# One zero-padded strip of 64 rows a head for the attention scores, and the last stage's weight splits and routing rearranged, in a four-block transformer kernel on eight cores

**Trace summary.** One profiled execution on the slowest core, in us unless ns is written; L12 is line 12 of the kernel. 1 busy time (PEld: TensorE's weight loads), 2 busy tenths in 40 slices (PEclk: granted clock), 3 DMA queues, 4 the chain that ended last, 5 costly groups with the idle time before them and its releaser, 6 DMA issues. The chain is left out here.

```text
span 390.5 us, 7498 instructions; the slowest of 8 cores (385.7 to 390.5 us)
## 1 busy us (share of the span) xinstructions
PE 333.9 (86%) x2827; PEld 273.8 (70%) x2827; DVE 214.6 (55%) x489; ACT 187.2 (48%) x427; POOL 145.9 (37%) x82
## 2 busy tenths in 40 slices
PE   0888986697599999999999378999998849699996
PEld 0444755465499888888888246987876738699996
DVE  3477774625836343354541357774345427878863
ACT  2276753222356656457663174554243416366441
POOL 2100060300387595677882057533200002646600
PEclk9999999555599999999999758999588957899999
DMA  5598600680038999999998035440000004133000
GB/s 141 145 321 274 227 2 0 206 285 1 0 111 160 262 288 286 310 297 315 318 293 292 3 111 163 161 163 2 0 2 0 3 0 164 51 132 142 3 2 24
DMA packets 37035, 55.24 MB, mean 141 GB/s; under 512 B 2666, under 2 KB 27656, under 8 KB 36872
## 3 DMA queue, kind: packets, MB, share of 16 engines
q1 hardware_dynamic: 36472, 54.53, 46.1%
q10 hardware_dynamic: 528, 0.24, 0.3%
HBM read 53.38 MB, written 0.23 MB: 137 GB/s over the span
## 5 line engine op out<-in xcount | busy, mean ns | idle before, releaser
L775 POOL TENSOR_TENSOR w_first<-w_staged,w_first 128x1024 f16<-128x1024 f32 x32 | 71.4, 2252 | 56.9 <-ACT w_first L766 56.9
L1353 POOL TENSOR_TENSOR m_split<-w_staged,m_split 128x1024 f16<-128x1024 f32 x24 | 51.1, 2140 | 46.4 <-ACT m_split L1346 23.3
L1283 PE MATMUL ex_yb<-w_second,ex_h 128*128 128x256 f32 x256 | 59.1, 384 | 0.3 <-DVE ex_yf L1174 0.2
L1283 PEld LDWEIGHTS ex_yb<-w_second,ex_h 128*128 128x128 f32 x256 | 47.4, 190 | 6.4 <-issue 0.5
L1271 PE MATMUL ex_hid<-ex_xT,w_first 128*128 128x128 f16 x768 | 47.6, 224 | 1.2 <-ACT ex_xT L1215 0.8
L1271 PEld LDWEIGHTS ex_hid<-ex_xT,w_first 128*128 128x128 f16 x768 | 45.0, 100 | 4.0 <-issue 3.1
L1228 ACT ACTIVATE ex_h<-ex_hid,b 128x128 f32<-128x128 f32 x128 | 36.1, 374 | 11.5 <-PE ex_hid L1271 11.5
L766 DVE CAST w_first<-w_staged 128x1024 f16<-128x1024 f32 x15 | 16.1, 1080 | 28.3 <-DMA w_staged<-in_w 24.0
L1179 DVE SCALAR_TENSOR_TENSOR ex_y<-ex_yf,ex_slot_gate,ex_y 128x256 f16<-128x256 f32 x16 | 25.4, 1589 | 9.3 <-ACT ex_y L1242 9.3
L2070 PE MATMUL ex_z<-hT,m_split 128*128 128x224 f16 x192 | 25.4, 271 | 3.8 <-DVE ex_p L1996 3.8
L2001 DVE TENSOR_TENSOR ex_split<-ex_p,ex_split 128x224 f16<-128x224 f32 x32 | 26.3, 822 | 0.2 <-ACT ex_split L2043 0.2
(11 more groups left out here) (333 smaller groups left out, 598.6 us busy)
## 6 DMA issues: line engine op xcount, KB each, us to landing
w_staged<-in_w SPq DMA_DIRECT2D x16, 1024.0 KB, 15.8
w_second<-in_w SPq DMA_DIRECT2D x16, 1024.0 KB, 14.5
w_staged<-in_m_w SPq DMA_DIRECT2D x24, 512.0 KB, 6.0
b<-in_b SPq DMA_DIRECT2D x1, 2048.0 KB, 12.4
xa_wl<-in_w0l SPq DMA_DIRECT2D x1, 768.0 KB, 12.6
k<-khi SPq DMA_DIRECT2D x16, 46.9 KB, 7.3
ctx<-in_ctx SPq DMA_DIRECT2D x2, 281.2 KB
rows<-in_rows SPq DMA_DIRECT2D x1, 544.5 KB, 18.2
```

The costliest lines, as they stand in the source:

```text
L775: eng.tensor_tensor(core.w_first[:, e % RING, 1, at], core.w_staged[:, e % STAGES, at], core.w_first[:, e % RING, 0, at], ALU.subtract).th ...
L1283: last = pe.matmul(yb[0:SLOTS, 0:D], h[:, e % 2, f, :], core.w_second[:, e % RING, f * D:(f + 1) * D], start=(f == 0), stop=(f == FC - 1))
L1353: eng.tensor_tensor(core.m_split[e][:, 1, n, :], core.m_staged[:, e % M_STAGED, n, :], core.m_split[e][:, 0, n, :], ALU.subtract).then_inc ...
```

**Old kernel.**

| what | value |
|---|---|
| time, median of 3 runs | 390.41 us (389.53 to 406.32) |
| the profiled execution: time, span of its slowest core | 392.3 us, 390.5 us |
| TensorE busy, weight loads | 333.9 us (86%), 273.8 us (70%) |
| VectorE, ScalarE, GpSimd busy | 214.6, 187.2, 145.9 us |
| mean granted TensorE clock, slowest core | 0.891 |
| 244 to 252 us: TensorE, VectorE, ScalarE busy | 8.00, 5.86, 4.69 us |
| the 32 maxima of `cmax` on VectorE (L1590) | 17.1 us, 545 ns each |
| casts of weight pieces on ScalarE (L1346), subtractions on GpSimd (L1353) | 1048 and 2140 ns each |
| granted clock, 276 to 284 us; 284 to 288 us | 0.50; 0.86 |
| 310 to 320 us: TensorE busy | 5.48 us |

**Task.**

```python
x = x + tanh(g_xattn[0]) * L0_xattn(ctx, LN(x), mask)       # 4 heads of 64
x = x + tanh(g_ffn[0])   * L0_ffn(LN(x))                    # 16 experts, Sinkhorn routing
x = x + tanh(g_xattn[1]) * L1_xattn(LN(x), ctx, ctx)        # 16 heads of 16, 112 queries, 375 keys
x = x + tanh(g_ffn[1])   * L1_ffn(LN(x))

def L1_xattn(query, key, value):
    q, k, v = query @ Wq + bq, key @ Wk + bk, value @ Wv + bv      # per head of 16
    attn = softmax(einsum('bhqd,bhkd->bhqk', q, k) * 16 ** -0.5)
    return einsum('bhqk,bhkd->bqhd', attn, v) @ Wo + bo

def L1_ffn(x):
    h = x + causal_self_attention(rmsnorm(x, attn_norm_w))          # 16 heads of 16, rotary
    t = rmsnorm(h, ffn_norm_w)
    topv, topi = top_k(softmax(t @ router_w), 2)                    # 8 experts
    combine = topv / sum(topv), at topi
    ye = (silu(t @ w1[e]) * (t @ w3[e])) @ w2[e]                    # for all e, 256 -> 512 -> 256
    return h + sum_e combine[e] * ye
```

**Change tried.** All score terms of a head now stand in one strip of 64 rows (48 rows of terms, one row for the maximum, the rest filler that meets zeros), and two heads share 128 rows. The turned queries `q1T` and `q2T` are kept in zeroed buffers so that a head's 112 columns hold only its own 64 rows; a score block becomes four products of 112 columns, one a head, with 128 rows each, and the transposes go by pairs of heads and half batch entries. The maxima run three groups ahead; turning with the maxima waits for eight of them. A third array of keys falls away; the remaining one is filled first. The weights of a fifth expert are split in the stage at (three more casts and subtractions); the remaining nine subtractions of ex1 go to VectorE, two after each expert. The routing choice is spread over the first five products, its exponential is a power on GpSimd, the residual update moves into the stage at, and the table of Silu is loaded there.

```diff
-M_PIECES = {"at": range(0, 3 * 4), "ex1": range(3 * 4, 3 * E1)}
+M_PIECES = {"at": range(0, 3 * 5), "ex1": range(3 * 5, 3 * E1)}
+M_LOW_BY = ["pool" if j in M_PIECES["at"] else "dve" for j in range(3 * E1)]
...
-DIAGONAL = 128 + PAD
+STRIP = 128 // 2
+TERMS = 3 * HD1
...
-    core.q1, core.q2 = (keep(n, [S, B, H1 // HG, HG * DIAGONAL], F16) for n in ("q1", "q2"))
+    core.q = keep("q", [S, B, H1 // 2, 2 * STRIP], F16)
+    core.q1T, core.q2T = (keep(n, [128, 2, 2, H1 // 4, S], F16) for n in ("q1T", "q2T"))
...
-        core.k1, core.k2 = (keep(n, [128, B, H1 // HG, C], F16) for n in ("k1", "k2"))
+        core.k = keep("k", [128, B, H1 // 2, C], F16)
...
-        first, second = slice(i * PAD, i * PAD + HD1), slice(i * PAD + HD1, (i + 1) * PAD)
-        for odd in range(2):
-            of = slice((HG * odd + i) * HD1, (HG * odd + i + 1) * HD1)
-            for to, at, half in ((self.core.k1, first, self.khi), (self.core.k1, second, self.klo), (self.core.k2, first, self.khi)):
-                sp.dma_start(to[at, :, odd:H1 // HG:2, :], half[of, :, :, :]).then_inc(self.core.k_moved, 16)
+        for h in (2 * i, 2 * i + 1):
+            of, pairs = slice(h * HD1, (h + 1) * HD1), slice(h // 2, H1 // 2, H1 // 2 // DC)
+            for n, half in enumerate((self.khi, self.klo, self.khi)):
+                first = h % 2 * STRIP + n * HD1
+                sp.dma_start(self.core.k[first:first + HD1, :, pairs, :], half[of, :, :, :]).then_inc(self.core.k_moved, 16)
...
-                pool.memset(core.k2[:], 1.0).then_inc(prep.k2_filled, 1)
+                pool.memset(core.k[:], 1.0).then_inc(prep.k_filled, 1)
...
+def wait_low(core, eng, n):
+
+    for by in ("pool", "dve"):
+        after(eng, core.m_low[by], M_LOW_BY[:n].count(by))
+
+
 def mixture_low(core, eng, j):
 
     e, n = divmod(j, 3)
     eng.wait_ge(core.m_high, j + 1)
     eng.tensor_tensor(core.m_split[e][:, 1, n, :], core.m_staged[:, e % M_STAGED, n, :], core.m_split[e][:, 0, n, :],
-                      ALU.subtract).then_inc(core.m_low, 1)
+                      ALU.subtract).then_inc(core.m_low[M_LOW_BY[j]], 1)
...
+    def turned(half, what):
+
+        return [(what, half // 2, half % 2)] if 0 <= half < 2 * B else []
+
+    order = [("cx", 0, 0), ("cx", 1, 0), ("cq", 0, 0), ("cq1T", 0, 0)]
+    order += [e for i in range(HG) for e in of(0, "cmax", HG, i)] + of(1, "cmax", HG, 0) + of(1, "cmax", HG, 1) + [("cq1T", 0, 1)]
+    order += of(1, "cmax", HG, 2) + of(1, "cmax", HG, 3) + of(2, "cmax", HG, 0) + [("cq2T", 0, 0)] + of(2, "cmax", HG, 1)
     for g in range(len(groups) + 1):
-        order += of(g, "cst", CT, 0) + of(g + 2, "cmax", HG, 0) + of(g + 1, "cq2T")
-        order += fill.get((g, 0), []) + of(g, "cst", CT, 1) + of(g + 2, "cmax", HG, 1)
-        order += fill.get((g, 1), []) + of(g, "cst", CT, 2)
-        order += of(g - 1, "cpv", HG, 0) + of(g + 2, "cmax", HG, 2) + of(g - 1, "cpv", HG, 1)
-        order += fill.get((g, 2), []) + of(g + 2, "cmax", HG, 3) + of(g - 1, "cpv", HG, 2)
-        order += of(g + 3, "cq1T") + of(g - 1, "cpv", HG, 3) + fill.get((g, 3), [])
+        odd = g % 2
+        order += of(g, "cst", CT, 0) + (of(2, "cmax", HG, 2) if g == 0 else []) + of(g + 3, "cmax", HG, 0) * (g > 0)
+        order += fill.get((g, 0), []) + of(g, "cst", CT, 1) + (of(2, "cmax", HG, 3) if g == 0 else []) + of(g + 3, "cmax", HG, 1) * (g > 0)
+        order += turned((g + 1) // 2, "cq2T") * odd + fill.get((g, 1), []) + of(g, "cst", CT, 2)
+        order += (of(3, "cmax", HG, 0) + of(3, "cmax", HG, 1)) * (g == 0)
+        order += of(g - 1, "cpv", HG, 0) + of(g + 3, "cmax", HG, 2) + of(g - 1, "cpv", HG, 1) + fill.get((g, 2), [])
+        order += of(g + 3, "cmax", HG, 3) + of(g - 1, "cpv", HG, 2) + turned(g // 2 + 2, "cq1T") * (1 - odd)
+        order += of(g - 1, "cpv", HG, 3) + fill.get((g, 3), [])
...
+    order += [("sst", 0, 0), ("sxr", 1, 0), ("smax", 0, 3), ("sst", 0, 1), ("sx", 1, 0), ("sq2T", 0, 1), ("spv", 0, 0), ("sst", 0, 2),
+              ("sqk", 1, 0), ("spv", 0, 1), ("sst", 0, 3), ("sturn", 1, 0), ("spv", 0, 2), ("spv", 0, 3), ("shalf", 1, 0),
+              ("sout", 0, 0), ("sq1T", 1, 0), ("skT", 1, 0), ("shT", 0, 0), ("smax", 1, 0), ("smax", 1, 1), ("skT", 1, 1),
+              ("sq1T", 1, 1), ("sv", 1, 0), ("sq2T", 1, 0), ("smax", 1, 2), ("sst", 1, 0), ("smax", 1, 3), ("sst", 1, 1),
...
-                 ("cst", 1, 5): 1, ("cst", 1, 8): 1}
+                 ("cst", 1, 5): 1, ("cst", 1, 8): 1, ("cst", 1, 11): 1, ("sst", 0, 1): 1, ("sst", 0, 3): 1}
 M_LOWS_AFTER = {("cq1T", 0, 0): 4, ("cst", 0, 2): 2, ("cst", 0, 5): 1, ("cst", 0, 8): 1, ("cst", 0, 11): 1, ("cst", 1, 2): 1,
-                ("sxr", 0, 0): 1, ("shalf", 0, 0): 1}
-
-
+                ("sxr", 0, 0): 1, ("shalf", 0, 0): 1, ("shalf", 1, 0): 3}
...
+        def query(qT, n, h):
+
+            return qT[:, n % 2, h % 2, h // 2 % NC, :]
+
+        def strips(qT, n, bank, rows):
+
+            for odd in range(2):
+                of = slice(odd * STRIP, odd * STRIP + rows)
+                yield qT[of, n % 2, odd, :, :].rearrange("p c s -> p (c s)"), bank[:].bitcast(F16)[of, 0:W]
+
+        def head(c, i):
+
+            return H1 // 2 * (c // 2) + 2 * i + c % 2
...
                         dve.wait_ge(q1T_written, n)
-                        after(dve, st_written, CT * (n - 4))
-                        dve.tensor_copy(q1T[:, n % 4, :], bank_of("cq1T", b, j)[:].bitcast(F16)[:, 0:W]).then_inc(q1T_ready, 1)
+                        after(dve, max_written, 2 * HG * (n - 2))
+                        for to, of in strips(q1T, n, bank_of("cq1T", b, j), TERMS):
+                            dve.tensor_copy(to, of).then_inc(q1T_ready, 1)
                     if what == "cq2T":
                         n = at("cq2T", b, j)
                         dve.wait_ge(q2T_written, n)
-                        after(dve, st_written, CT * (n - 4))
-                        dve.tensor_copy(q2T[:, n % 4, :], bank_of("cq2T", b, j)[:].bitcast(F16)[:, 0:W]).then_inc(q2T_ready, 1)
+                        after(dve, st_written, 2 * CT * (n - 2))
+                        for to, of in strips(q2T, n, bank_of("cq2T", b, j), TERMS + 1):
+                            dve.tensor_copy(to, of).then_inc(q2T_ready, 1)
                     if what == "cmax":
                         dve.wait_ge(max_written, at("cmax", b, j))
...
-                        dve.tensor_tensor(k_places(b, 0)[:, :, HD1:PAD], qk[:, b, 1, :, :], k_places(b, 0)[:, :, 0:HD1],
-                                          ALU.subtract).then_inc(sk1_ready, 1)
+                        dve.tensor_tensor(places(kk, b)[:, :, HD1:2 * HD1], qk[:, b, 1, :, :], places(kk, b)[:, :, 0:HD1],
+                                          ALU.subtract).then_inc(sk_ready, 1)
                         dve.wait_ge(sq1_ready, n)
-                        dve.wait_ge(q2T_written, at("cq2T", b, NC - 1))
-                        dve.tensor_tensor(diagonal(q2, b)[:, :, 0:HD1], qk[:, b, 0, :, :], diagonal(q1, b)[:, :, 0:HD1],
+                        dve.tensor_tensor(third(q, b), qk[:, b, 0, :, :], places(q, b)[:, :, 0:HD1],
...
+                        dve.scalar_tensor_tensor(out=core.x[:, b, :], in0=core.base[:, b, :], scalar=core.gate[0:S, 3:4],
+                                                 in1=core.x[:, b, :], op0=ALU.mult, op1=ALU.add)
...
-                        act.activation(k_places(b, 0)[:, :, 0:HD1], qk[:, b, 1, :, :], ACT.Copy).then_inc(khi_ready, 1)
-                        act.activation(diagonal(q1, b).rearrange("p h (two d) -> p h two d", two=2),
-                                       widen(qk[:, b, 0, :, :], 2, 2), ACT.Copy).then_inc(sq1_ready, 1)
-                        act.activation(k_places(b, 1)[:, :, 0:HD1], qk[:, b, 1, :, :], ACT.Copy).then_inc(sk2_ready, 1)
+                        act.activation(places(kk, b)[:, :, 0:TERMS].rearrange("p h (z d) -> p h z d", z=3)[:, :, 0:3:2, :],
+                                       widen(qk[:, b, 1, :, :], 2, 2), ACT.Copy).then_inc(khi_ready, 1)
+                        act.wait_ge(q2T_written, at("cq2T", b, 1))
+                        act.activation(first_two(q, b), widen(qk[:, b, 0, :, :], 2, 2), ACT.Copy).then_inc(sq1_ready, 1)
...
+                        if n == B * NC:
+                            act.preload_act_table_set("silu_and_others")
...
-                            pe.wait_ge(m_ready, at("cmax", b, j * HG + HG - 1))
-                        for i in range(HG):
-                            last = pe.transpose(bank[:].bitcast(F16)[:, i * S:(i + 1) * S],
-                                                own_block((q1, q2)[what == "cq2T"], b, j, i), idh)
+                            pe.wait_ge(m_ready, at("cmax", b, 2 * HG * (j + 1) - 1))
+                        for i in range(NC):
+                            last = pe.transpose(bank[:].bitcast(F16)[:, i * S:(i + 1) * S], q[:, b, NC * j + i, :], idh)
                         last.then_inc((q1T_written, q2T_written)[what == "cq2T"], 1)
```

(127 more changed lines are left out.)

118 lines of the change are left out of this document (54 added, 64 removed).

**Forecast.** The prediction took TensorE to set the pace where the change acts. From 390.4 us it subtracted 5 us net for the attention and 6 us for the last stage, giving 379.4 us, range 373.5 to 385.5 us.

**Outcome.** The edit cost 4.9% of the run time.

The change made the kernel slower. The ratio of the time after to the time before is 1.049, with a 95% interval of 1.046 to 1.053; two runs each took 408.9 and 409.5 us against 389.5 and 390.4 us. The forecast was 379.4 us.

A forecast was written before the change was run, and what follows sets the result against it.

The forecast's parts named there:

- What bounds the stage: Middle of the first attention: TensorE sets the pace, busy 8.00 of 8.00 us, so shorter TensorE work comes off almost whole.
- The work removed: Attention: TensorE work falls by 9 us together, from score blocks, transposes and causal blocks.
- scores 4.3: Attention: a score block goes from 0.38 to 0.20 us; 24 blocks give back 4.3 us.
- turns 3.2: Attention: 64 of 128 transposes go, at about 0.05 us each, saving 3.2 us.
- causal blocks 1.5: Attention: eight causal blocks lose a 448-column product each, saving 1.5 us.
- What that is worth: Attention: the 9 us come off the end, less what is given back, net 5 us.
- 4 us given back: Attention: 2.2 us for the later first turn, 2 us for self-attention's short waits, serial tail, added casts and subtractions.
- Its strongest way to the other side: Attention gaps halve the clock beyond 10 us, VectorE's subtractions delay products: about 388 us; chance within 2% 0.21.
- The later start: Attention start: first turn with maxima waits for eight reductions instead of four, some 2.2 us before the first exponential.
- The last stage: Last stage: 3.8 us TensorE wait, 1.3 us at low clock and about 1 of small stalls go: 6 us.

**Why the prediction was wrong.**

The main cause: in the changed kernel TensorE runs the cross attention at half clock. From 240 to 280 us its granted clock is 0.54 instead of 0.94, and over the attention stage that costs 41.4 us instead of 13.5, while the work, counted at full clock, fell from 70.1 to 61.6 us. Two things that came with the strips took part in it. The columns of one 448-column product in each of 24 score blocks are gone; put back as overwritten products, they brought the clock to 1.00 between 250 and 260 us in all cores, and the attention stage fell from 114.4 to 121.8 us to 102.2 to 109.7 us although nothing but work was added. And the start has more gaps, as eight maxima come before the first turn with them: all eight cores lose the clock there, 3.4 us after it was raised, and six of them do not get it back for 47.8 us. With products added to every score block or to the first six, wide or narrow, no core fell so early. That the gaps are what makes the early fall is likely and not shown, as the added products bring columns too, and as six cores with one score product left out kept the clock with as many gaps. The table gives the first stretch at full clock in the cross attention, and the length of the attention stage, in the eight cores of one execution each (on three chips):

| kernel | full clock, us | attention stage, us |
|---|---|---|
| before | 30.7 to 37.5 | 96.8 to 98.5 |
| the change without the strips | 30.7 | 98.4 to 98.7 |
| before, score products cut in four | 34.1 to 41.0 | 98.5 to 101.8 |
| before, one score product of two left out | 20.5 to 30.7 in six cores, 3.4 in two | 96.6 to 100.6, 116.6 and 116.8 |
| changed | 3.4 | 114.4 to 121.8 |
| changed, a 448-column product added to each block | 27.3 to 30.7 | 102.2 to 109.7 |
| changed, wide products in the first six blocks only | 13.7 to 17.1 in seven cores, 27.3 in one | 106.3 to 115.8 |
| changed, four 28-column products added to each block | 6.8 to 17.1 | 109.7 to 124.4 |

- **What bounds the stage.** The prediction took TensorE as the engine that sets the pace, and that is right: after the change it is busy 20.00 of 20.00 us from 250 to 270 us.
- **The work removed.** It forecast 9 us less TensorE work at full clock (scores 4.3, turns 3.2, causal blocks 1.5). TensorE's busy time, each microsecond multiplied by its granted clock, fell by 8.5 us over the stage, and a score block of four narrow products took 0.22 us at full clock against 0.20 forecast. Right.
- **What that is worth.** It then took these 9 us off the end, with 4 us given back, for a net gain of 5 us: every remaining product was priced at the clock that it had before. This is the step that failed. The attention stage became 23.3 us longer. Products that the change leaves alone, those with the values and those for the maxima, went from 34.9 to 50.9 us busy.
- **Its strongest way to the other side.** It named the clock: it would be at half for longer than 10 us, and the time about 388 us. The mechanism was named, but sized at a few microseconds instead of 27.9. It was put down to more gaps, and that is half of it: the clock fell in the start, after 3.4 us in which TensorE was busy 2.0 to 2.1 us, against 2.2 to 2.6 us in the first 3.4 us at full clock before; but it then stayed down with TensorE busy 10.00 of 10.00 us, and two cores that had got it back at 246 us lost it again at 253 us almost without gaps (busy 5.92 of 6.00 us). The chance of 0.03 for slower followed from that size.
- **The later start.** It forecast 2.2 us for the eight maxima before the first turn. The first score product starts 14.4 us into the stage instead of 12.3, so 2.1 us later. Right as a delay; that the gaps of this start also cost the clock was not in the sum. With three wide products in front of each of the first six score blocks the clock survived the start, was held for 13.7 to 17.1 us in seven of eight cores, and then fell to 0.50 by 260 us. So the start lost it first, and the work behind it would not have held it in seven of eight cores.
- **Cutting and half-zero rows.** Four products of 112 columns in place of one of 448, tried in the kernel before, left its clock at 1.00 from 240 to 280 us and its stage at 98.5 us in the cores compared. The half-zero rows stayed in the run with the wide products, and the clock came back.
- **Work in general.** Four products of 28 columns per block in place of one of 448 added as much TensorE work, 66.5 to 67.6 us at full clock in the stage beside 67.3 to 67.8. They put the fall off by less, to 6.8 to 17.1 us after the rise against 27.3 to 30.7. So work in general explains part of what the wide products brought back, and their columns the rest.
- **The last stage.** The forecast was 6 us less. It took 63.6 us instead of 69.1, so 5.5 us: the VectorE operations of 2.10 and 1.63 us beside GpSimd's subtractions became 0.17 and 0.24 us, TensorE's wait of 3.8 us and the stretch at 0.56 behind it are gone, and the nine subtractions of 1.22 us on VectorE delay nothing. Right. With these parts alone and no strips the kernel took 385.8 us, with spans of 381.2 to 384.0 us against 385.1 to 388.6 of the kernel before on the same chip.

The Trainium skill says, in "TensorE: Matmul & The Clock Gate", section "What's actually happening", that the throttled state is the default and activity releases it. The two levels are those of this trace. In this trace activity without a gap did not release it: TensorE was busy 10.00 of 10.00 us at 0.50.

The Trainium skill says in "SBUF — State Buffer", section "SBUF: two separate sides", that VectorE and GpSimd share a port pair under an exclusive lock, which a VectorE operation with two inputs from SBUF can meet. The trace agrees: the 32 subtractions that make the low halves of the last stage, two inputs each, took 822 ns on average beside GpSimd and 382 ns without it.

What stays open: the runs tell the columns of the score products from their cutting, and in part from the start and from added work in general. A changed kernel with the start of before was not tried, so how the loss divides between start and columns is not known. The run with the narrow products was made on another chip than the one with the wide ones. With one score product left out the place of the fall was seen in two cores; for the other ten of the twelve it is taken from their spans. The low clock of these twelve is not the one that cores of the kernel before show on that chip, as those end at 395.4 to 398.5 us and not at 405; why some cores fell and others not stays open. The runs do not say how much of the clock in the self attention went with the causal blocks and the halved turns; with the wide products in the cross attention the stage was still 102.2 to 109.7 us long and the clock cost 16.8 to 24.1 us in it. Wide products there were not tried.

**What to carry to other kernels.**

Price removed TensorE work twice: at the clock that the stage has, and with the whole stage at half clock if the removed products are its widest. A stage of mostly 17-column products with a weight load each may owe its clock to a few wide ones between them. The busy share did not tell it here, as 10.00 of 10.00 us went with 0.50 and 9.55 of 10.00 us with 1.00; the clock line of the page did. Look also at what TensorE does just after the clock comes up: the changed kernel lost it there in every core, with more gaps than before. And test it cheaply: take one product per block out of the old kernel, or put one overwritten product into the new one, and read the clock before rewriting a layout.

**What the hardware showed that I had not expected.**

TensorE at 1.2 GHz for 40 us while busy 40.00 of 40.00 us, in two cores of an execution whose six others, with the same program, had 0.81 to 0.88 of full clock in the same stretch and ended 12 to 19 us earlier. A kernel with 24 products added was faster than the one without: core spans of 387.7 to 397.1 us against 400.3 to 407.7, on two chips on which the kernel before has 385.1 to 388.6 and 385.7 to 390.5 us. And a power of 16 values in 112 rows on GpSimd took 2.90 us, where the exponential of the same tile on ScalarE had taken 0.22 us; it was hidden, since its result is asked for only at the fourth product.
